# Expert rows turned by a transposing DMA in place of a plain load and TensorE's transposes

## The edit

The row load becomes a transposing DMA (fp16, 128 rows of 512 halves) from `rows_d` to a new buffer `xcol` (128 partitions x 4 x 128). ScalarE's copy, TensorE's `turn` and the bank M1 leave this path; VectorE copies `xcol` to `xT` once the DMA has landed and the first layer has read the `xT` of before. There is one buffer `xcol`, and the load of tile i + 2 waits until the copy of tile i + 1 has left it; two loads are issued ahead of the loop where three were.

```diff
@@ -132,9 +132,7 @@
         hf = xt[:].rearrange("p a b -> p (a b)")
         hh = xnT[:].rearrange("p a b -> p (a b)").bitcast(F16)[:, 0:HID]
         hl = xnT[:].rearrange("p a b -> p (a b)").bitcast(F16)[:, HID:2 * HID]
-        xrow = sb("xrow", [P, XW])
-        xrow2 = xn[:, 0]
-        xrow16 = xrow2.bitcast(F16)
+        xcol = sb("xcol", [P, 4, P], F16)
         xT = sb("xT", [P, 4 * P], F16)
         meta_cw = sb("meta_cw", [P, 1])
         meta_in = sb("meta_in", [P, 1], U32)
@@ -155,7 +153,7 @@
         names = """consts cin cin_k cin_q x_in xr_in ct_in bn ag lnv_s y0 nw xn_s xnT_ps xnT_sb qk_ps p1 r_s p2 p3
             v_ps v_sb vaug_s a_done red b_done exp pv pve pvt rec_s attn_g attnT_ps attnT_sb o_ps x1_s xb
             x1_st bn2 ag2 lnv2 y02 nw2 xn2_s xh xl xn2T_ps xn2T_sb lgT_ps lgT_sb lg_ps rtc ex cw_s rank_ps
-            slot idw sct maxT neg fin warm_src ones_s kst_ones tabs padd w_s w_h w_l wprep xrow_in xrow_s t_ps xT_s
+            slot idw sct maxT neg fin warm_src ones_s kst_ones tabs padd w_s w_h w_l wprep xcol_in xT_s
             s1 gelu hh_s hl_s s2 y_s meta scat ponce wgt plc passed""".split()
         S = {k: sem("s_" + k) for k in names}
         st_part = [sem(f"s_st{i}") for i in range(4)]
@@ -177,7 +175,6 @@
             eng.dma_start(rows_d[bass.ds(c + e * REGION, P)], pad_row[:]).then_inc(S["padd"], 16)
 
         A4 = M[1].rearrange("p (q j r) -> p q j r", q=TT, j=4)
-        XT16 = M1[:].bitcast(F16)[:, 0:4 * P]
 
         def rows_of(m):
             return M[m].rearrange("p (a n) -> p a n", a=2)
@@ -312,8 +309,8 @@
 
             def load_row(i, at):
                 if not isinstance(i, int) or i:
-                    wait(sp, S["xrow_s"], i)
-                sp.dma_start(xrow[:], rows_d[bass.ds(at, P), 0:XW]).then_inc(S["xrow_in"], 16)
+                    wait(sp, S["xT_s"], i + 1)
+                sp.dma_start_transpose(xcol[:], rows_d[bass.ds(at, P), 0:XW].bitcast(F16)).then_inc(S["xcol_in"], 16)
 
             def load_meta(i):
 
@@ -325,17 +322,16 @@
                 sp.dma_start(meta_in[:], rows_d[bass.ds(at, P), W_ID:W_ID + 1].bitcast(U32),
                              allow_slow_non_contiguous=True).then_inc(S["meta"], 16)
 
-            at0, at1, at2 = (row_at(i) for i in range(3))
+            at0, at1 = (row_at(i) for i in range(2))
             last = sp.value_load(tab[0:1, 0, E:E + 1], min_val=8, max_val=MAXT)
             wait(sp, S["padd"], 16 * E)
             wait(sp, S["sct"], 16 * 2 * TT * B)
             load_row(0, at0)
             load_row(1, at1)
-            load_row(2, at2)
             with sp.Fori(0, last) as i:
-                load_row(i + 3, row_at(i + 3))
+                load_row(i + 2, row_at(i + 2))
                 load_meta(i)
-            wait(sp, S["xrow_in"], last * 16 + 48)
+            wait(sp, S["xcol_in"], last * 16 + 32)
             wait(sp, S["scat"], last * 16 + 16)
 
 
@@ -675,21 +671,12 @@
                 pad(act, e)
             last = act.value_load(tab[0:1, 0, E:E + 1], min_val=8, max_val=MAXT)
 
-            def row_copy(i):
-                act.wait_ge(S["xrow_in"], 16 * i + 16)
-                if not isinstance(i, int) or i:
-                    act.wait_ge(S["t_ps"], i)
-                copy(xrow2, xrow[:]).then_inc(S["xrow_s"], 1)
-
-            row_copy(0)
-            row_copy(1)
             with act.Fori(0, last) as i:
                 for k in range(2):
                     act.wait_ge(S["s1"], 2 * i + k + 1)
                     act.wait_ge(S["hl_s"], 2 * i + k + 1)
                     nc.scalar.activation(hf[:, T * k:T * k + T], A[:, k, :], ACT.Gelu,
                                          scale=1.0 / WSC).then_inc(S["gelu"], 1)
-                row_copy(i + 2)
 
 
         @block.vector
@@ -1031,8 +1018,10 @@
             last = dve.value_load(tab[0:1, 0, E:E + 1], min_val=8, max_val=MAXT)
 
             def xT_copy(i):
-                dve.wait_ge(S["t_ps"], i + 1)
-                v.tensor_copy(xT[:], XT16).then_inc(S["xT_s"], 1)
+                if not isinstance(i, int) or i:
+                    dve.wait_ge(S["s1"], 2 * i)
+                dve.wait_ge(S["xcol_in"], 16 * i + 16)
+                v.tensor_copy(xT[:], xcol[:].rearrange("p c n -> p (c n)")).then_inc(S["xT_s"], 1)
 
             def h_split(i, wait_s2):
                 for k in range(2):
@@ -1306,14 +1295,6 @@
             rank_piece(t)
 
 
-            def turn(i):
-
-                pe.wait_ge(S["xrow_s"], i + 1)
-                pe.wait_ge(S["xT_s"], i + 1)
-                for c in range(4):
-                    i_ = tr(XT16[:, P * c:P * c + P], xrow16[:, P * c:P * c + P], ident16[:])
-                i_.then_inc(S["t_ps"], 1)
-
             def up(i, q):
 
                 pe.wait_ge(S["xT_s"], i + 2)
@@ -1353,18 +1334,15 @@
                 hi = pe.value_load(tab[0:1, 0, bass.ds(e + 1, 1)], min_val=1, max_val=MAXT)
                 pe.wait_ge(wld[q], 16 * (pair + 1))
                 up(lo, q)
-                turn(lo + 1)
                 if not first:
                     down(lo - 1, 1 - q)
                 with pe.If(lo + 1 < hi):
                     with pe.Fori(lo + 1, hi) as i:
                         up(i, q)
-                        turn(i + 1)
                         down(i - 1, q)
                 with pe.Else():
                     pass
 
-            turn(0)
             expert(0, 0, True)
             expert(0, 1, False)
             with pe.Fori(1, E // 2) as pair:
```

## What the kernel has to compute

```python
x = x + attention(layernorm(x), ctx, ctx)           # wq, wk, wv, wo with biases
xf = layernorm(x).reshape(-1, 256)
probs = softmax(xf @ router_w.T)
topv, topi = top_k(probs, 2)
topv = topv / (topv.sum(-1) + 1e-9)
cw = (one_hot(topi, 8) * topv[..., None]).sum(1)     # weight of each expert for each token
h = gelu(einsum("td,edh->teh", xf, w1))              # 256 -> 1024
y = einsum("teh,ehd->ted", h, w2)                    # 1024 -> 256
out = x + einsum("te,ted->td", cw, y)
```

## Baseline

| | |
|---|---|
| time, median of 3 runs | 1091.58 us (1082.84 to 1092.12) |
| profiled execution, its own time | 1080.21 us |
| its span | 1078.6 us |
| mean granted clock of TensorE | 0.967 of full speed |
| busy in the span: PE, PEld, DVE, ACT, POOL | 91%, 55%, 68%, 47%, 39% |
| stretch 850 to 950 us: PE, PEld, DVE, ACT, POOL busy | 97.09, 91.61, 52.07, 27.00, 30.67 us of 100 |
| expert tiles (indirect stores of L490) | 68 |
| DMA share of the stretch 850 to 950 us | 0.42 |

### One profiled run, no edit

One profiled execution on the slowest core, in us unless ns is written; L12 is line 12 of the kernel. 1 busy time (PEld: TensorE's weight loads), 2 busy tenths in 40 slices (PEclk: granted clock), 3 DMA queues, 4 the chain that ended last, 5 costly groups with the idle time before them and its releaser, 6 DMA issues.

```text
span 1078.6 us, 24703 instructions
## 1 busy us (share of the span) xinstructions
PE 980.4 (91%) x8168; PEld 593.6 (55%) x8171; DVE 729.2 (68%) x1727; ACT 504.6 (47%) x965; POOL 420.7 (39%) x417
## 2 busy tenths in 40 slices
PE   6799998998999989999989776899999999999995
PEld 3133443333433424433433232898898989998995
DVE  3688788888888888888886755454455545554553
ACT  4267675675675665756756641222222222222221
POOL 5016324644464365166254554123233323322332
PEclk9599999999999999999999998999999999999998
DMA  5845563763764645546636235234534353434332
GB/s 156 191 121 145 147 183 82 231 169 109 216 179 113 206 134 173 172 109 188 186 87 199 79 143 193 45 49 119 124 51 117 49 126 49 117 49 120 47 48 39
DMA packets 118473, 136.43 MB, mean 126 GB/s; under 512 B 30960, under 2 KB 108912, under 8 KB 115344
## 3 DMA queue, kind: packets, MB, share of 16 engines
q1 hardware_dynamic: 100928, 99.62, 33.7%
q0 software_dynamic: 14064, 34.51, 13.8%
q10 hardware_dynamic: 3424, 1.60, 0.5%
HBM read 83.05 MB, written 52.37 MB: 126 GB/s over the span
## 4 chain that ended last, share of the span: by engine, by line
PE 68%; DVE 13%; DMA 8%; ACT 4%; issue 3%; POOL 1%; SPq 0%; POOLq 0%; ACTq 0%; DVEq 0%
PE PV L1339 15%; PE A L1326 14%; PE PV L1204 10%; PE A L1183 8%; PE Bp L1192 7%; DVE mx L745 6%; PE M L1096 4%; DMA meta_in<-rows_d 3%; PE M L1138 3%; PE M L1104 2%; DMA qst<-mneg 2%; ACT pT L629 2%; PE M L1122 1%; PE M L1152 1%; DMA out_rows<-pvs,meta_id 1%
## 5 line engine op out<-in xcount | busy, mean ns | idle before, releaser
L745 DVE TENSOR_REDUCE mx<-A 128x1 f32<-128x512 f32 x512 | 334.5, 684 | 100.0 <-PE A L1183 97.7
L629 ACT ACTIVATE pT<-Bp 128x512 f32<-128x512 f32 x512 | 283.1, 598 | 172.0 <-PE Bp L1192 170.0
L1183 PE MATMUL A<-kst,qst 96*128 96x512 bf16 x512 | 204.0, 400 | 25.7 <-DVE mx L745 15.8
L490 POOL DMA_INDIRECT out_rows<-pvs,meta_id x68 | 112.7, 1657 | 282.4 <-DVE pvs L1052 253.7
L1192 PE MATMUL Bp<-qst,kst 98*128 98x512 bf16 x512 | 197.8, 389 | 16.6 <-ACT pT L629 8.1
L690 ACT ACTIVATE xt<-A 128x512 f32<-128x512 f32 x136 | 81.3, 598 | 262.5 <-DVE xnT L1045 250.1
L1339 PE MATMUL PV<-whl,xnT 128*128 128x256 f16 x1632 | 189.4, 273 | 11.0 <-DVE xnT L1045 11.0
L1326 PE MATMUL A<-xT,whl 128*128 128x128 f16 x3264 | 193.4, 219 | 2.8 <-DVE xT L1035 2.0
L1326 PEld LDWEIGHTS A<-xT,whl 128*128 128x128 f16 x3264 | 187.3, 98 | 5.7 <-issue 3.4
L1339 PEld LDWEIGHTS PV<-whl,xnT 128*128 128x128 f16 x1632 | 156.5, 98 | 29.4 <-DVE xnT L1045 12.4
L1183 PEld LDWEIGHTS A<-kst,qst 96*128 96x128 bf16 x512 | 50.3, 99 | 194.1 <-DVE mx L745 103.3
(11 more groups left out here) (168 smaller groups left out, 958.7 us busy)
## 6 DMA issues: line engine op xcount, KB each, us to landing
wst<-in_w SPq DMA_DIRECT2D x16, 1024.0 KB, 8.0
wsp<-wsh SPq DMA_DIRECT2D x16, 1024.0 KB, 4.5
whl<-wsp POOLq DMA_DIRECT2D x8, 2048.0 KB, 8.9
xrow<-rows_d SPq DMA_DIRECT2D x71, 128.0 KB, 2.2
scr_k<-parts SPq DMA_DIRECT2D x48, 128.0 KB
kst<-scr_k SPq DMA_DIRECT2D x32, 192.0 KB, 3.9
scr_q<-parts SPq DMA_DIRECT2D x48, 128.0 KB
qst<-scr_q SPq DMA_DIRECT2D x32, 192.0 KB, 3.1
```

The costliest lines, as they stand in the source:

```text
L490: pool.indirect_dma_start(out, bass.IndirectOffsetOnAxis(meta_id[:, 0:1], axis=0), ys, None, compute_op=ALU.add).then_inc(S["scat"], 16)
L629: nc.scalar.activation(pT[:, s % 2, j, :], Bp[:, j % 2, :], ACT.Exp).then_inc(S["exp"], 1)
L745: v.tensor_reduce(mx[:, (h // 4) % 2, h % 4, j:j + 1], A[:, bank["a", k], :], AX.X, ALU.max).then_inc(S["red"], 1)
L1183: mm(A[:, bank["a", k], :], qst[0:KS, g, h % 4, P * j:P * j + P], kst[0:KS, g, h % 4, :], start=True, stop=True).then_inc(S["a_done"], 1)
```

## Expected

The prediction took TensorE to set the pace of the expert phase at 5.52 us per tile. From 1091.6 us it took 15 us for the transposes and added 2 us for late rows: 1078 us, range 1066 to 1170 us.

## Timing with the edit

Slower: a run takes 2.0% more time than it did.

| | before | after |
|---|---|---|
| median, us | 1087.21 (1082.25 to 1092.12, 4 runs) | 1107.43 (1105.07 to 1117.88, 4 runs) |
| ratio, 95% interval | | 1.0205 [1.0115, 1.0294] |
| profiled execution, us | 1080.21 | 1106.54 |
| its span, granted clock of TensorE | 1078.6, 0.967 | 1104.9, 0.952 |
| first to last start of the first layer (67 intervals), us | 678.21 to 1058.89: 380.7 | 676.06 to 1085.09: 409.0 |

The kernel became about 2% slower, 20 us by the medians. In the profiled executions the span grew by 26.3 us, and the expert phase, between the first and the last tile, by 28.3 us.

The account below looks back on a forecast made before the run.

Parts of the forecast that it names:

- The step that failed: At expert weight loads: turned row late mostly inside the identifiers' load wait (6.27 us); 0 to 2 us per expert, 2 us in all.
- The transfer's own time: Staging-buffer loop, every tile: turned transfer estimated at 3 to 4 us; up to 4.6 us fits before it sets the pace.
- The gain of 0.22 us per tile: TensorE, expert phase: removing four transposes shortens a tile from 5.52 to 5.30 us, 15 us over 68 tiles.
- the sum: Whole kernel: 1091.6 us, less 15 us for the transposes, plus 2 us for late rows, about 1078 us.
- The other side: Every tile: turned transfer takes 6 us, loop 6.7 us in place of 5.52, kernel near 1170 us; slower given 0.38.

## Afterwards

### Why the prediction was wrong

The changed kernel was forecast at 1078 us, faster by the four transposes; it measured 1107.43 us against 1087.21 us, ratio 1.0205 [1.0115, 1.0294].

**The main cause.** At the six weight loads of the expert phase 2 MB are loaded beside the rows. At five of them the turned row lands 9.8 to 17.4 us after its issue, and with one staging buffer no row is ahead of it. TensorE runs dry: it waits 3.6 to 5.1 us for the row's copy at each of the five, 21.3 us in all, and its matmuls run slower behind the wait. Its tiles at the six places take 43.3 us more than undisturbed ones, where those of the kernel before took 11.0 us more: 32.3 us lost. With the weight loads cut to 64 of 8192 columns the changed kernel fell from 2.05% above the kernel before to 0.9% below it, and the kernel before with the same cut fell by 1.3%, so the two came out at 1072.80 and 1069.33 us, nearly even.

**The step that failed.** The prediction saw that transfers are held up where weights are loaded, and said that the turned row would be late mostly inside the wait for the identifiers' load that was there already, at 2 us in all. That term was mis-sized: it is 32.3 us. The two waits did not overlap. At three of the five places TensorE waited for the row alone, 3.56 to 4.16 us; at the two others it waited 4.22 and 3.38 us for the second layer's input and then 4.73 and 5.09 us for the row. The kernel before has late rows too: at five of the six places its plain row landed 8.3 to 9.6 us after its issue, 0.2 us after the weights, where the turned row of the changed kernel landed within 1.3 us of them. But there the lateness was hidden by a second buffer, ScalarE's copy, which the change removes; the copy cost nothing on the path and was worth its buffer. The plain kernel with nothing changed but this run-ahead (two loads ahead, released by the copy into xT) took 1099.11 us, 1.55% above the kernel before.

**A second part lies with the turned transfer.** In the profiles that plain kernel without the run-ahead lost 18.7 us at the weight loads, the changed kernel 32.3 us. Most of the difference of 13.6 us stands at two places, where the two tiles at the weight load took 23.6 and 22.6 us, against 15.7 to 16.2 us at the other three where TensorE waited for a row. At these two the weight load itself landed after 18.4 and 16.2 us, where the six of the kernel before took 8.3 to 10.2 us; the turned load had been issued 0.26 and 0.37 us ahead of it. At 0.04 and 0.87 us ahead the weights took 9.5 and 8.2 us, and behind a plain row that was 0.11 and 0.23 us ahead of them 9.9 and 10.2 us. These are two places of one profile, and no run moved the two issues against each other. The page "DMA: Bandwidth & Descriptors" of the Trainium skill, section "Rules for kernel authors", says that transfers issued from different engines run on the same 16 DMA engines and interleave. The trace agrees in so far as a row on SyncE's queue is held up by weights on GpSimd's.

With ScalarE's copy and the run-ahead put back and only the transposes left to the DMA, the kernel took 1094.37 us, still 1.01% above the kernel before. There the wait had moved: TensorE waited 29.1 us ahead of its second layer, where it had waited 11.0 us in the kernel before, and VectorE's wait ahead of that ended 32 times with the identifiers' load, which is issued on the same queue as the turned loads (110.5 us; 25.3 us in five times in the kernel before). How the turned loads bring this about, by their longer issue or by their packets, was not separated.

**The transfer's own time was no obstacle.** The prediction estimated 3 to 4 us for a turned row and found that 4.6 us could be borne. With weight loads and indirect stores cut, it landed in 2.7 us (median), against 2.1 us of the plain load in the kernel before with the same cuts. The page "Advanced Engine Details and Errata" of the Trainium skill, section "X-Bar Transpose (TRN2)", says that transposing DMAs are as fast as regular ones. The trace comes near that for a row away from large transfers, and also at three of the weight loads, 9.8 to 10.3 us against 8.3 to 9.6 us; at the two others the turned row took 16.7 and 17.4 us.

**The gain of 0.22 us per tile was real and mostly could not be kept.** Undisturbed tiles take 5.30 us, as forecast, against 5.52 us. What the sum left out is the next limit: the round of the indirect store, from one tile's store to the next. It takes about 4.3 us to land in the longer tiles and 1.4 us up to the next issue, 5.6 to 5.8 us, and 3.9 us and so about 5.3 us in the others. At 5.52 us per tile it was mostly hidden. Away from the weight loads the tiles of the changed kernel took 10.6 us in sum above 5.30 us each. With the weight loads cut, the changed kernel had 28 of its 67 intervals between 5.33 and 5.9 us and no gain left. With the store replaced by a small plain one as well, it took 1054.10 us, against 1066.73 us of the kernel before with the same cuts: 12.6 us, close to the 15 us that the prediction had for the transposes. Why the store lands later in some tiles is not settled. In those tiles the turned load was issued 1.85 us behind the store, in the others 2.0 to 2.4 us behind it, and in the kernel with the run-ahead put back 2.7 us or more behind it in nearly all, where 51 of 52 stores away from the weight loads landed in 3.6 to 4.1 us. That suggests that the two transfers overlap, but no run changed the distance alone.

**The other side** was named in the prediction as a turned transfer of 6 us in every tile, with 1170 us. The kernel did become slower, but by rare waits at the weight loads and not by every tile.

### What to carry to other kernels

A copy that costs nothing on the path may still be a buffer: before it goes, look how late its input comes at the worst place of the program, not how late in the median, and count how many tiles run ahead of it there. When work is taken from the engine that sets the pace, look for the next round that is nearly as long (here a store whose round took 5.3 to 5.8 us beside a tile of 5.52 us), since it caps the gain. Where a small load is issued beside a large one, its landing can be set by the large one (8.3 to 9.6 us in place of 2.2 us for a plain row here), so what must not be late there has to be loaded a tile earlier.

### What the runs showed of the hardware

A turned load of 128 rows of 1 KB is moved in more and smaller packets: packets under 512 B rose from 30960 to 67905 in the whole kernel, about 528 for each of 70 loads, and its issue takes 1.2 us of the queue against 0.33 us. At the place where the row came latest, TensorE waited 4.2 us, ran the second layer in 4.4 us and waited 4.7 us; the granted clock was 0.56 over the next 5.1 us (2.4 GHz is 1.00, 1.2 GHz is 0.5), and the 48 matmuls of the first layer took 4.94 us in place of 2.84 us. At the five places the tile behind the wait for the row took 6.59 to 7.40 us in place of 5.30 us: a late row is paid for a second time, by 1.3 to 2.1 us. In two places a weight load issued 0.26 and 0.37 us behind a turned load took 18.4 and 16.2 us, about twice the 8.3 to 10.2 us of the kernel before; which part of the two transfers is in the way of the other was not tried. What was issued on any queue while a weight load ran mostly landed with it: in the kernel before the plain row 0.2 us behind the weights at five places, and the indirect store 0.7 to 0.8 us behind them at all six.
